# An attention layer with routed experts on eight cores: who weighs the half tiles of values, and where the third token projection stands

### Which function is being tuned?

```python
# x: [2, 1024, 128]; all float32
xn = layernorm(x)
# first layer: 16 heads of 8, rotary keys and queries
q, k, v = heads(xn @ wq.T + bq), heads(xn @ wk.T + bk), heads(xn @ wv.T + bv)
q, k = rotate(q), rotate(k)
first = softmax(q @ k.T / sqrt(8)) @ v @ wo.T + bo
# second layer: 8 heads of 128, 8 experts for values and for outputs, 2 chosen by each token
gate_v, gate_o = get_sel(xn, sel_v_w), get_sel(xn, sel_o_w)      # [b, s, h, e]
q, k = einsum('bsd,hpd->bhsp', xn, q_w), einsum('bsd,hpd->bhsp', xn, k_w)
xv = einsum('bsd,hedp->bshep', xn, v_w)
v = einsum('bshep,bshe->bhsp', xv, gate_v)                       # the weighing of values
att = softmax(einsum('bhqp,bhkp->bhqk', q, k) / sqrt(128))
ctx = einsum('bhqk,bhkp->bqhp', att, v)
out = einsum('bshep,hepd->bsd', ctx[:, :, :, None, :] * gate_o[..., None], o_w)
return x + first + out
```

### What was edited?

ScalarE weighs the second halves of tiles 0 to 3 alone, and GpSimd adds them in batches of two tiles. VectorE takes the second halves of tiles 4 and 5 too, as one more V item. The order of the items in a step is written anew. In front, the projection of tiles 4 and 5 moves from ahead of the first keys to behind the first maximum, that of tiles 6 and 7 behind the second, and five matmuls whose results are not used are put around the turning of the first keys.

```diff
-ACT_TILES = NT - 2
+ACT_TILES = NT // 2
 BATCH = ACT_TILES // 2
...
     return [("V", h, 0, 0), ("A", h, 0), ("M", h, 0), ("V", h, 2, 0), ("A", h, 1), ("A", h, 2), ("M", h, 1), ("V", h, 4, 0),
-            ("A", h, 3), ("T", h), ("V", h, 6, 0), ("A", h, 4), ("V", h, 6, 1), ("A", h, 5)]
+            ("A", h, 3), ("T", h), ("V", h, 4, 1), ("V", h, 6, 0), ("V", h, 6, 1)]
...
-    before = [maxima[0], ("I", 6), maxima[1], maxima[2], ("F", 0), maxima[3], maxima[4], ("F", 1), maxima[5],
+    before = [maxima[0], ("I", 4), maxima[1], ("I", 6), maxima[2], ("F", 0), maxima[3], maxima[4], ("F", 1), maxima[5],
...
-    for item, b in zip(second_layer_order(0), [20, 17, 21, 23, 19, 20, 25, 26, 22, 26, 29, 25, 29, 27]):
+    for item, b in zip(second_layer_order(0), [20, 17, 21, 23, 19, 20, 25, 26, 22, 26, 28, 29, 30]):
...
-FRONT = [("I", 0), ("I", 2), ("I", 4), ("K", 0, 0), ("K", 0, 1)]
+FRONT = [("I", 0), ("I", 2), ("K", 0, 0), ("K", 0, 1)]
...
-    v01, a0, m0, v23, a1, a2, m1, v45, a3, turn, v67, a4, v67b, a5 = second_layer_order(s + 1)
+    v01, a0, m0, v23, a1, a2, m1, v45, a3, turn, v45b, v67, v67b = second_layer_order(s + 1)
     return [v01, scores[0], scores[1], post[0], a0, scores[2], m0, v23, a1, post[1], scores[3], a2, m1, products[0], v45,
-            a3, post[2], turn, products[1], v67, a4, products[2], v67b, a5, products[3]]
+            a3, post[2], turn, products[1], v45b, products[2], v67, v67b, products[3]]
...
-        move_projected(4)
...
-        project_values(4)
         keep_warm(2)
...
         turn_keys(0, 0)
+        pe.wait_ge(k_read, 3)
+        keep_warm(2, d_at(0))
         turn_keys(0, 1)
+        keep_warm(3, d_at(0))
...
             if last < ACT_TILES:
                 pe.wait_ge(v_summed, 2 * s + last // BATCH + 1)
             else:
-                pe.wait_ge(d_freed, D_AT["V", s, NT - 2, 1] + 1)
+                pe.wait_ge(d_freed, D_AT["V", s, last - 1, 1] + 1)
```

### What does the profiler show before the change?

How to read it: one execution, slowest core, us unless ns; L and a number is a source line. 1 busy time by engine, 2 the same in 40 slices (tenths; PEclk the granted TensorE clock), 3 DMA queues, 4 the chain that set the end, 5 groups by cost and what they waited for, 6 DMA issues and landing times.

```text
span 268.5 us, 4528 instructions; the slowest of 8 cores (266.4 to 268.5 us)
## 1 busy us (share of the span) xinstructions
PE 256.1 (95%) x1509; PEld 206.1 (77%) x1509; DVE 218.9 (82%) x621; ACT 158.3 (59%) x391; POOL 164.7 (61%) x118
## 2 busy tenths in 40 slices
PE   8979798989999999999999999999999999999983
PEld 7767575656676778878888888888888888888972
DVE  4987999999777565768888987987988888889476
ACT  2484798878788856637536634643763562655502
POOL 3485400082700592798597597597787959539982
PEclk9997999999999999999999999999999999999999
DMA  4700000011000012220220201202012003200000
GB/s 127 253 2 2 0 0 4 0 16 64 0 2 0 7 74 79 81 78 1 81 73 5 79 11 71 73 7 78 9 71 81 0 1 75 85 0 0 0 2 20
DMA packets 3480, 10.84 MB, mean 40 GB/s; under 512 B 385, under 2 KB 898, under 8 KB 3330
## 3 DMA queue, kind: packets, MB, share of 16 engines
q1 hardware_dynamic: 3312, 10.49, 12.8%
q10 hardware_dynamic: 146, 0.07, 0.1%
HBM read 10.43 MB, written 0.13 MB: 39 GB/s over the span
## 4 chain that ended last, share of the span: by engine, by line
PE 70%; DVE 15%; POOL 8%; issue 3%; ACT 2%; DMA 1%; POOLq 0%; DVEq 0%
PE psum L872 14%; PE psum L874 14%; PE psum L873 14%; PE psum L1000 8%; DVE max_pad L1280 6%; PE psum L1087 5%; PE psum L1070 5%; PE psum L891 3%; PE psum L940 3%; POOL p_sum L436 2%; POOL wo_lo L390 2%; POOL part L419 1%; DMA x_all<-in_x 1%; PE psum L857 1%; POOL p_sum L439 1%
## 5 line engine op out<-in xcount | busy, mean ns | idle before, releaser
L628 ACT ACTIVATE prod<-psum,gates 128x128 f32<-128x128 f32 x192 | 54.8, 371 | 50.7 <-PE psum L874 50.7
L1305 DVE SCALAR_TENSOR_TENSOR v_f<-psum,gates,v_f 128x128 f32<-128x128 f32 x256 | 69.6, 343 | 6.0 <-PE psum L874 6.0
L872 PE MATMUL psum<-wv_hi,x_hi 128*128 128x512 f32 x128 | 56.1, 438 | 0.0
L874 PE MATMUL psum<-wv_lo,x_hi 128*128 128x512 f32 x128 | 50.5, 394 | 0.0
L873 PE MATMUL psum<-wv_hi,x_lo 128*128 128x512 f32 x128 | 50.4, 394 | 0.0
L1280 DVE TENSOR_REDUCE max_pad<-psum 128x1 f32<-128x1024 f32 x32 | 38.0, 1217 | 5.6 <-PE psum L891 5.4
L673 ACT ACTIVATE prob<-psum 128x512 f32<-128x512 f32 x64 | 34.6, 607 | 6.9 <-PE psum L1087 6.4
L1303 DVE TENSOR_SCALAR v_f<-psum,gates 128x128 f32<-128x128 f32 x64 | 19.5, 347 | 21.5 <-PE psum L874 20.9
L419 POOL TENSOR_TENSOR part<-prod 128x768 f32<-128x768 f32 x16 | 29.5, 1843 | 7.6 <-ACT prod L628 7.5
L385 POOL TENSOR_TENSOR wv_lo<-raw_v,wv_hi 128x1024 fp32r<-128x1024 f32 x8 | 19.2, 2395 | 23.8 <-ACT wv_hi L591 18.1
L436 POOL TENSOR_TENSOR p_sum<-prob 128x1024 f32<-128x1024 f32 x8 | 19.0, 2380 | 21.3 <-ACT prob L695 15.9
(11 more groups left out here) (169 smaller groups left out, 484.3 us busy)
## 6 DMA issues: line engine op xcount, KB each, us to landing
raw_v<-in_wv SPq DMA_DIRECT2D x8, 512.0 KB, 3.9
raw_o<-in_wo SPq DMA_DIRECT2D x7, 512.0 KB, 3.9
wqk_s<-in_wqk SPq DMA_DIRECT2D x1, 1024.0 KB, 5.8
x_all<-in_x SPq DMA_DIRECT2D x2, 256.0 KB, 3.6
raw_v<-in_wo SPq DMA_DIRECT2D x1, 512.0 KB, 5.9
w_in_s<-in_w_in SPq DMA_DIRECT2D x1, 256.0 KB, 4.5
out<-acc SPq DMA_DIRECT2D x1, 128.0 KB, 1.7
rest_s<-in_rest_in SPq DMA_DIRECT2D x1, 69.0 KB, 1.8
```

Of the source, the lines that this page charges most:

```text
L628: ins = act.activation(prod[:, t, e, :], bank[:, e * P:(e + 1) * P], ACT.Copy, scale=gates[:, col:col + 1])
L872: pe.matmul(bank, l_hi, r_hi, start=True, stop=False)
L874: return pe.matmul(bank, l_hi, r_lo, start=False, stop=True)
L1305: ins = dve.scalar_tensor_tensor(out=outs[side], in0=src, scalar=g, in1=outs[side], op0=ALU.mult, op1=ALU.add)
```

### How long did it take before?

| | |
|---|---|
| time, median of 3 runs | 270.7 us (270.14 to 270.97) |
| the profiled execution | 270.25 us, span 268.5 us on the slowest core |
| spans of the cores | 266.4 to 268.5 us |
| busy over the span | PE 95%, DVE 82%, POOL 61%, ACT 59% |
| window 167 to 191 us | PE 24.0, DVE 20.72, POOL 19.15, ACT 13.87 us busy |
| the same matmuls of a step (L940), in the chain | at 147.19, 168.79, 190.35 and 211.94 us |
| granted clock, windows 20 to 21, 21 to 22, 22 to 23 us | 0.50 each |
| granted clock, 23 to 24 and 24 to 26 us | 0.86 and 1.00 |
| the run of maxima on DVE (L1280) in the chain | 6.4% of the span |

### What happened to the run time?

New time over old: 1.0063, so slower.

The change makes the kernel slower: 272.47 us (272.03 to 272.93) against 270.84 us, ratio 1.0063 with a 95% interval of 1.0045 to 1.0081, so 1.6 to 1.7 us. The two profiled executions lie further apart (270.25 and 272.81 us), so what is read from them adds up to more.

A forecast was written before the change was run, and what follows sets the result against it. TensorE's matmuls were taken to set the pace in the second layer's steps, VectorE's maxima the path in front up to 45 us. 270.7 - 1.0 (front) - 0.6 (end) + 0.9 (steps) = 270.0 us, range 268.2 to 272.6.

The forecast's parts named there:

- a gain of 1.0 in front: First maximum and VectorE's run of maxima: fewer projections ahead and warming matmuls may hold the clock; up to 1.4, counted 1.0 us.
- a gain of 0.6 at the end: Last context matmuls: shorter GpSimd additions bring the sums forward over 2 us, then context matmuls and their split limit; 0.6 us gained.
- a loss of 0.9 in the steps: Second layer's steps: VectorE's added bank may make a matmul wait, 0.1 to 0.3 us a step, 0.9 us over seven.
- the side that had been given a chance of 0.30: Whole kernel: slower than before, chance 0.30, against faster 0.45 and the same 0.25.
- three banks 1.4 and 2.3 us apart: Around a step's end: three 2.15 us banks so spaced make VectorE reach the sums bank about 0.6 us late.
- The adverse case of the forecast: Clock still falls, no front gain; VectorE at 96% of the period stalls TensorE 0.4 us in seven steps: 272.9 us.
- the start of VectorE's run as 22.98 us: In front: VectorE's run of maxima starts only at 22.98 us and is the path up to 45 us.

The follow-up runs named there:

- The kernel with spread banks: Whole change with all of VectorE's new work, TensorE's item order altered at the end of a step; 270.49 us, ratio 0.9981 to the kernel before.
- A fourth: Changed kernel with the added bank filled ahead of the step's second context product instead of behind it; 273.85 us, ratio 1.0124 to the kernel before.

### Why was the prediction wrong?

**Outcome.** The forecast was 270.0 us, 0.7 us faster, by a gain of 1.0 in front, a gain of 0.6 at the end and a loss of 0.9 in the steps. The kernel became 1.6 us slower (272.47 against 270.84 us). The time lay within the stated range of 268.2 to 272.6 us, on the side that had been given a chance of 0.30.

**The main cause.** The new order of a step lets TensorE fill VectorE's PSUM banks (one filling of a region each) too close behind each other. VectorE drains two regions in turn, so a bank can be filled only when the one two before it is drained. From the start of a bank's last matmul to the first matmul that reuses its region takes 2.73 us (2.72 and 2.74 in the change; of the 2.72, 0.50 until VectorE starts, 2.16 for its 8 instructions, 0.06 the way back). With ScalarE's items of tiles 4 and 5 gone, only one half-tile bank and one context product stand between at two places, 2.49 and 2.31 us of matmuls. TensorE, busy all the time before, waits there in every step: a step takes 21.96 us instead of 21.56. Over seven steps that is 2.8 us. With the new steps alone, behind the old front, the kernel took 273.48 us against 270.68; the gain at the end is in it, and so is 0.3 us lost among the beats of the first layer.

**That it is the order, and not the load.** The old kernel with its old load of VectorE, and only its last two banks put next to each other, was 2.2 us slower (273.14 against 270.92 us, ratio 1.0074), though VectorE sat idle for 2.49 us ahead of them. The changed kernel with all of VectorE's new work, but with a ScalarE item put behind the added bank and a context product moved between the last two banks, ran at 21.59 us a step and took 270.49 us against 270.92. And leaving out half of the added bank's weighing, 1.0 us of VectorE's work in a step, left the step at 21.95 us (272.06 us in all): the wait at the first place went, and at the second it grew from 0.12 to 0.43 us.

**The step of the forecast that failed.** It saw that TensorE might wait for a bank, and named three banks 1.4 and 2.3 us apart, but sized the wait from VectorE's load (20.8 of 21.56 us) and how late it would come to the bank of the probabilities' sums, at 0.1 to 0.3 us a step, 0.9 us in all. That term is mis-sized: the steps lose 0.40 us each. What binds is not how much VectorE has to do in a step, but one hand-over, one drain and the way back against what TensorE has in between. Most of it could be read before: VectorE started 0.50 us after a bank's last matmul (183.98 to 184.48) and drained for 2.16 us, 2.66 us without the way back, while the six matmuls of a bank (182.63 to 183.98), a context product (184.90 to 185.57) and two distances of 0.23 make 2.48 us. The adverse case of the forecast had the size right, 0.4 us a step, but its reason, VectorE at 96% of the period, fell: with that work cut by 1.0 us a step the loss stayed.

The Trainium skill, Perfetto Trace Analysis, section Optimization Strategy, says that the same gap repeating on the engine that should be saturated can mean too few buffers for the next tile. The traces here agree, with 0.40 us in every step; another buffer was not tried here, and what stands between two uses of one was enough to bring the step to 21.59 us. The Trainium skill, Perfetto Trace Analysis, section Identifying the Most-Contended Engine, says to optimize the engine of the highest occupancy first, where TensorE is to be judged by MFU and by the busy time of its weight loads. 1.0 us less work a step for VectorE, at 20.56 of 21.95 us busier than the weight loads with 18.04, brought no shorter step here.

**The front was right in kind and mis-sized.** The term was 1.0 us. With the new front alone the kernel took 270.11 us against 270.68, a gain of 0.6 (ratio 0.9978). The first maximum no longer runs at half clock, but a clock of 0.50 was not avoided on all cores: it came at 29.4 to 30.2 us, on two of eight cores in the profile of the change and three in that of the front alone, against four at 19.4 to 19.9 us before. On the slowest core the first eight maxima ended 2.1 us earlier (28.87 against 31.00 us), but VectorE then idled 1.33 us among the later ones, and the eleventh ended only 0.65 us earlier. The forecast read the start of VectorE's run as 22.98 us; a first maximum had been taken at 20.91, so the early fall cost that maximum's delay and a break of 0.84 us behind it. The slowest core sets the time, so a gain on the others is not seen.

**The end was right.** GpSimd's shorter additions took it off the chain (8% before, none after). From the first of the last context matmuls to the turn of the sums it takes 4.04 us instead of 4.54, a gain of 0.5 where 0.6 was forecast.

**What the forecast had no term for.** On cores with the full clock in front, 18.35 us pass between the last key maximum and the last head products before, and 18.64 after. The new front with the old order of items has 18.37, the old front with the new order 18.64, and the old kernel with only the order inside the later steps altered 18.36. So these 0.3 us come neither with the front nor with the order inside the steps, but with the first head's values, drained and placed otherwise among the beats. Which item costs them stays open. The kernel with spread banks has the same 18.64 and loses 0.72 us more in its first step, where TensorE waits once for VectorE with no item of ScalarE in between. That is why it keeps so little of the gains in front and at the end.

### What carries over to other kernels?

Where two buffers are used in turn, the test is not whether the draining engine has room in a step. It is whether, for each buffer, the producer's work between two fillings is longer than one drain and two hand-overs (here 2.73 us against 2.49 and 2.31 of matmuls). Items that drain elsewhere are spacers: taking them from between cost time here even with the draining engine idle for 2.49 us. When a change moves such items, write down the distance for every pair before counting load.

### What did the runs show of the hardware that was not expected?

- The hand-over costs more than it looks: 0.44 us from the start of a bank's last matmul to VectorE's first instruction (206.62 to 207.06), and 2.74 us from that same matmul to the reuse. It is the same within 0.02 us in three kernels with quite different idle time of VectorE ahead (0.31, 1.07 and 2.49 us). A fourth had 2.64 us at another place (178.54 to 181.18).
- The first matmul after a wait has its own distance to the next: 0.34 us after the gap at 184.88 to 185.34, where 0.23 is usual, so that the wait of 0.23 us there costs 0.34; but 0.30 us at 187.62, behind a context product, where 0.42 is usual (183.53 to 183.95), so that the wait of 0.12 us there is regained.
- With five warming matmuls and one projection fewer ahead, no core in five profiles had the early fall of the granted clock, which four of eight had before. The late fall came all the same, on one to three cores each. It does not belong to the new front alone: two kernels with the old front had it as well, on one and two cores (granted clock 0.58 to 0.66 over 30 to 33 us). In the profile of the change the two cores on which it fell had TensorE busy for 0.47 of the 2.00 us from 27 to 29 us, but so, within 0.03 us, had a core on which it did not.
